# Leaving out the unread 512-column matmul of each block of the first attention

**Trace summary.** One profiled execution on the slowest core, in us unless ns is written; L12 is line 12 of the kernel. 1 busy time (PEld: TensorE's weight loads), 2 busy tenths in 40 slices (PEclk: granted clock), 3 DMA queues, 4 the chain that ended last, 5 costly groups with the idle time before them and its releaser, 6 DMA issues.

```text
span 9923.3 us, 151456 instructions; the slowest of 8 cores (9873.7 to 9923.3 us)
## 1 busy us (share of the span) xinstructions
PE 6846.6 (69%) x55296; PEld 4021.5 (41%) x55296; DVE 3103.5 (31%) x7205; ACT 3203.6 (32%) x4193; POOL 910.6 (9%) x1830
## 2 busy tenths in 40 slices
PE   7877878887787835555547888865555555888873
PEld 3433434343343412222225666642222234666650
DVE  1212021221202124433442333324443342333336
ACT  4564847456384702222211111112222221111110
POOL 0000000000000012221210000011222110000000
PEclk9988989898898966556558888876655657888885
DMA  2000000000000020010022000020001014000023
GB/s 54 18 10 26 1 26 1 26 18 10 26 2 18 1 69 26 26 51 26 26 67 59 27 26 26 26 62 26 26 26 51 26 32 89 25 25 26 26 86 136
DMA packets 191668, 337.25 MB, mean 34 GB/s; under 512 B 15504, under 2 KB 81040, under 8 KB 187876
## 3 DMA queue, kind: packets, MB, share of 16 engines
q1 hardware_dynamic: 97096, 159.69, 5.4%
q0 software_dynamic: 20128, 67.17, 3.4%
q10 hardware_dynamic: 73728, 100.70, 2.7%
HBM read 277.24 MB, written 100.66 MB: 38 GB/s over the span
## 4 chain that ended last, share of the span: by engine, by line
PE 41%; DVE 21%; ACT 18%; issue 9%; DMA 5%; POOL 3%; another core or an unknown queue 1%; DVEq 1%; ACTq 0%; SPq 0%; POOLq 0%
ACT P L488 16%; PE PS L1039 6%; PE PS L1041 6%; PE PS L1057 6%; PE PS L580 5%; DVE NMX L778 4%; PE PS L281 2%; DVE PTB L796 2%; PE PS L650 2%; PE PS L673 2%; DMA xA<-X1Ts 1%; PE PS L342 1%; PE PS L302 1%; PE PS L640 1%; PE PS L315 1%
## 5 line engine op out<-in xcount | busy, mean ns | idle before, releaser
L488 ACT ACTIVATE P<-PS 128x1024 bf16<-128x1024 f32 x2048 | 2016.5, 1023 | 637.4 <-PE PS L327 326.9
L1039 PE MATMUL PS<-H2B,W1S 128*128 128x256 bf16 x5632 | 1239.9, 273 | 143.4 <-DMA W1S<-w 112.6
L1041 PE MATMUL PS<-H2B,W1S 128*128 128x256 bf16 x5632 | 1239.0, 273 | 0.0
L342 PE MATMUL PS<-VVT,P 128*128 128x65 bf16 x16384 | 867.9, 197 | 350.9 <-ACT P L488 250.8
L342 PEld LDWEIGHTS PS<-VVT,P 128*128 128x128 bf16 x16384 | 686.4, 100 | 780.1 <-issue 712.8
L1057 PE MATMUL PS<-ACTB,W2S 128*128 128x256 bf16 (+1 forms) x5632 | 796.1, 304 | 205.1 <-DVE X3T L1141 202.2
L650 PE MATMUL PS<-VRING,PTB 128*128 128x65 bf16 x2400 | 203.2, 229 | 992.3 <-DVE PTB L796 992.3
L327 PE MATMUL PS<-QV,KV 64*128 64x512 bf16 x4096 | 839.0, 406 | 8.1 <-DVE RSB L235 7.4
L332 PE MATMUL PS<-WQ 128*128 128x512 bf16 x2048 | 837.1, 409 | 0.0
L872 ACT ACTIVATE PB<-PS,NMX,INB 128x640 bf16<-128x640 f32 (+4 forms) x512 | 435.4, 851 | 1174.8 <-DVE NMX L785 1023.4
L1057 PEld LDWEIGHTS PS<-ACTB,W2S 128*128 128x128 bf16 (+1 forms) x5632 | 586.3, 108 | 429.0 <-issue 296.1
(11 more groups left out here) (168 smaller groups left out, 7532.0 us busy)
## 6 DMA issues: line engine op xcount, KB each, us to landing
W1S<-w POOLq DMA_DIRECT2D x2, 10920.0 KB, 82.6
XCs<-xT SPq DMA_DIRECT2D x8, 2048.0 KB, 11.7
XRs<-xT SPq DMA_DIRECT2D x64, 256.0 KB, 2.8
xA<-X1Ts ACTq DMA_DIRECT2D x64, 256.0 KB, 2.4
XR<-xA SPq DMA_DIRECT2D x64, 256.0 KB, 3.9
xB<-X2T ACTq DMA_DIRECT2D x64, 256.0 KB, 3.9
xC<-X3T ACTq DMA_DIRECT2D x128, 128.0 KB, 1.7
XR<-xC SPq DMA_DIRECT2D x64, 256.0 KB, 3.5
```

The lines of the kernel that those rows point to most:

```text
L342: m = pe.matmul(PS[:, ab + qs * 65:ab + qs * 65 + 65], P2[kc % 2][:, g * 512 + qs * 128:g * 512 + qs * 128 + 128], VVT[p % 2][:, g * 2080 ...
L488: a.activation(P2[b % 2][:], PS[:, c0:c0 + 1024], AF.Exp, scale=1.0 / 1024.0).then_inc(p_exp, 1)
L1039: pe.matmul(PS[0:M, c0:c0 + 256], W1S[:, wa:wa + M], r, start=(mc == 0), stop=(mc == 7))
L1041: m = pe.matmul(PS[0:M, 1024 + c0:1280 + c0], W1S[:, wa + 2730:wa + 2730 + M], r, start=(mc == 0), stop=(mc == 7))
```

**Starting point.**

| | before |
|---|---|
| time, median of 3 runs | 9943.36 us (9912.82 to 10109.17) |
| profiled execution, its own time | 9924.89 us |
| its span, slowest core | 9923.3 us |
| spans of the 8 cores | 9873.7 to 9923.3 us |
| mean granted TensorE clock of the cores | 0.772 to 0.774 |
| TensorE busy | 6846.6 us (69%) |
| ScalarE busy | 3203.6 us (32%) |
| VectorE busy | 3103.5 us (31%) |

**Task.**

```python
# x: (8, 4096, 1024), one batch element per core; 16 heads of 64
Q = (x @ Wq + bq) * scale;  K = (x @ Wk + bk) * scale;  V = x @ Wv + bv
Qr = jnp.transpose(Q.reshape(B * H, dk, L), (0, 2, 1))
Kr = K.reshape(B * H, dk, L)
w = softmax(jnp.matmul(Qr, Kr))
a = jnp.matmul(w, Vr).reshape(B, L, D)
x = layernorm(x + a @ Wo + bo)
```

**Modification.** The unread matmul behind each block's scores is taken out; nothing else is changed. It ran 8 x 8 x 32 = 2048 times.

```diff
@@ -329,7 +329,6 @@
                               QV[p % 2][64 * g:64 * g + 64, qb * 512:qb * 512 + 512],
                               start=True, stop=True, tile_position=(64 * g, 0))
             m.then_inc(s_mm, 1)
-            pe.matmul(PS[:, 0:512], WQ[:, 0:128], WQ[:, 0:512], start=True, stop=True)
 
         def pv(p, qb, kc):
             B = 256 * p + 32 * qb + kc
```

**After the run.** Run time went up by 3.2%.

The changed kernel took 10249.54 us (median of 4 runs, 10199.09 to 10275.81), the kernel before 9930.66 us on the same chip: the ratio is 1.0321 with a 95% interval of 1.0263 to 1.0380, slower. The prediction had 10220 us. In some executions of every kernel here one die or both show a lower granted clock and take longer, so ratios compare only executions without that, and single times of different executions can differ by 1 or 2% for that reason alone.

A forecast was written before the change was run, and what follows sets the result against it. ScalarE was taken to bound blocks at full clock, the chain through both engines at half clock without the matmul. Some four fifths of blocks at half clock gave about 280 us more: 10220 us, range 9890 to 10370.

The forecast's parts named there:

- No direct saving at full clock: Blocks at full clock: ScalarE bounds them at about 1.02 us each; the unread matmul only fills TensorE's slack, removal saves nothing.
- The price of a block at half clock: Blocks at half clock: near 1.52 us with the unread matmul, 1.25 us without, limited by the chain through both engines.
- How the clock is lost: Blocks without the unread matmul: TensorE busy roughly two thirds of the time, so the clock falls in most of 2048 blocks.
- the half-clock blocks might raise the clock for a while: Blocks at half clock: TensorE again about nine tenths busy, which may raise the clock for a while.
- The row from which the fall was inferred: Profile stretch with TensorE busy 2.28 of 4 us, after which the clock was at half within 8 us.
- The share of half-clock blocks: Blocks after the change: likeliest some four fifths at half clock, about 280 us more.
- The sum: Whole kernel: about 280 us more, 10220 us, from 34.8 us now per group of 32 blocks.
- a full fall: All blocks at half clock: 40.0 us a group, 333 us more, with slower transposes about 360.
- slower transposes: Transposes, if all blocks are at half clock: they raise the added time from 333 to about 360 us.
- four half-clock blocks in each group before: Groups of 32 blocks before the change: four at half clock, costing some 2 us of the 34.8 us.
- a slower tail: Tails between groups: slower transposes, the step from 333 to about 360 us; some 0.4 us a tail.
- The strongest way to the other side: Two thirds busy keeps full clock; blocks after tails take 1.25, not 1.52 us; saves 70 us, 9870 us; within 2%: 0.40.

**Why the prediction was right, and where a step of it missed.**

The kernel became slower because the first attention ran at half clock: of its windows with blocks alone 85% were at 1.2 GHz, against 2% before (by blocks 83% against 9%), and its end moved from 3447.8 to 3740.4 us on the median core, 293 of the 319 us by which the median time grew. The tails are the stretches between two groups of 32 blocks, in which TensorE waits for VectorE and the clock falls. With the unread matmul kept in only the first 8 of each 32 blocks the time was that of before (ratio 0.9987, 0.9924 to 1.0050): what it did was to bring the clock back after each tail.

- **No direct saving at full clock: right.** The prediction said that ScalarE sets the pace there, 1.02 us a block. After the change 20 exponentials still took 20.42 us.
- **The price of a block at half clock: right.** It was put at 1.25 us without the matmul, along the chain from the exponential through the values and the next scores, 2.51 us for two blocks. Measured were 2.47 us, 1.235 each: exponential 1.02, 0.15 to the values, 0.53 from there to the scores (0.58 in the prediction), and 0.77 to the next exponential. It had been 1.52 us with the matmul, so the change made half-clock blocks cheaper and made many more of them.
- **How the clock is lost: this step failed.** The prediction had the clock fall inside the blocks, as TensorE would be busy only two thirds of the time. TensorE was busy 2.90 of 4 us at full clock, but the clock held: no fall inside any of the 512 groups. It fell in the tails, as it had before the change, and mostly didn't return. At half clock TensorE was busy 3.5 to 3.8 of 4 us without the matmul, and only 115 of 512 groups rose again; with it all did. That the half-clock blocks might raise the clock for a while was foreseen, but only as a remark. The row from which the fall was inferred, 2.28 of 4 us busy ahead of half clock, was a tail and not a stretch of blocks.
- **The share of half-clock blocks: right in size.** It was put at four fifths; 85% of the windows and 83% of the blocks were at half clock. This was a guess between the extremes, and it came out close for another reason than the one given, so it was luck.
- **The sum: right in size, its terms less so.** About 280 us more were forecast, with a full fall at 360; the first attention took 293 us more. By the prediction's own block prices four fifths gives only some 240 us, or 260 with slower transposes. Two of its terms were too favourable to the change: it had four half-clock blocks in each group before, where 9% of 32, about three, were measured, and some 0.4 us for a slower tail, where from a group's last exponential to the next group's third it took 8.31 us against 7.57. The step from 260 to 280, for which it has no term, made up for part of this. Two groups at half clock from end to end are 44.2 us apart in the changed kernel, and groups before 38.3 us, so that 64 such groups would cost an estimated 378 us.
- **The strongest way to the other side** (the clock stays full and 70 us are saved) needed the clock to survive or to return after the tails. A kernel made so, with unread matmuls in the tails in place of those in the blocks, ended its first attention 47 us earlier than before, with a ratio of 0.9912 (0.9843 to 0.9980).

The slowest core took 57 us more than the slowest one before in the part that the change doesn't touch. There its granted clock was 0.81 on average from 5800 to 6200 us, where another core of the same die had 0.88. In windows of 4 us inside this stretch with TensorE busy 4.00 of 4 us it was 1.00 at 5850 and 6150 us and 0.81 at 5950 and 6050 us. So the average is a mixture, and 0.81 is a level by itself as well. In the whole execution core 0 had it for 777 us, core 1 for 638, cores 2 and 3 for 376 and 359, cores 4 to 7 never; in the profile before no core had it. The Trainium skill, page "TensorE: Matmul & The Clock Gate", section "Seeing it yourself", tells of a limiter of peak current that takes the whole die to 13/16 of the clock, 0.81, when three of its cores run dense matmuls. The value agrees, and so does that only cores of one die had it. Core 3 had none of it between 5800 and 6200 us of its own span, but its stretches and core 2's (from 62, 494, 967 and 2870 us) repeat those of core 0 (from 5927, 6358, 6831 and 8734 us) with a shift of about 5865 us. This fits four cores that went down together, two of which had started later; the trace has no common clock that would show it. No run isolated the cause, and it isn't part of the main effect.

Open is what exactly the clock's rise answers to. Shown is that the time that TensorE is occupied doesn't decide it alone. An unread matmul of 128 columns brought the clock up in all 512 groups when it read 128 partitions and in none when it read one, although TensorE was then busy 4.00 of 4 us at half clock. The kernel with one partition also had blocks of 1.31 instead of 1.23 us, so the real matmuls came 6% less often, and it multiplied other values, ones and a row of the bias; their share in its result was not separated. With 32 columns on 128 partitions neither differs from the 128 columns, as blocks took 1.23 us and the weights were the same, and yet a whole group stayed at half clock with TensorE busy 3.9 to 4.0 of 4 us in each window. The Trainium skill, page "TensorE: Matmul & The Clock Gate", section "Part 1: The HAM clock gate", says that the gate is set by "how busy the PE has been recently"; for busy in the sense of occupied, these runs don't bear that out.

**What to carry to other kernels.**

Before a matmul whose result nobody reads is taken out or put in, look at the granted clock on both sides of each pause of TensorE: whether it falls there, and what brings it back. Losing the clock and failing to regain it are two questions, and blocks that hold it may not be able to raise it. Where unread work is wanted, try it in the pause or just behind it, on all partitions and with fewer columns. Here 128 columns in every block did what 512 had done (ratio 0.9948, 0.9885 to 1.0012), and filling the tails instead ended the attention 47 us earlier (ratio 0.9912, 0.9843 to 0.9980). The intervals of these kernels overlap, so which place is best isn't shown.

**What the runs showed of the hardware.**

- Full clock was held for stretches of 20 blocks by a TensorE that was busy 2.8 to 2.9 of 4 us, while one that was busy 3.5 to 3.8 of 4 us at half clock was mostly not raised. The two directions behave differently under the same program.
- With an unread matmul of 32 columns TensorE was busy 3.9 to 4.0 of 4 us through a whole group and stayed at half clock.
- A matmul on one partition occupied TensorE fully (4.00 of 4 us) and did not raise the clock in any group of the 8 cores, with 512 as with 128 columns: 0.50 in the blocks.
- A one-partition matmul isn't cheap: at half clock the next matmuls came 0.53 us after it for 512 columns and 0.21 us for 128. On 128 partitions it was about 0.40 us for 512 columns and 0.13 to 0.19 us for 128.
- The rise varies from group to group near its limit (115 of 512 with no added columns, 395 with 32), and with it the spread of the cores: the first attention ended within 65 us on the 8 cores after the change, within 15 us before.
